# A decoder layer on one Trainium2 core: pooling, batch norm and gating as one program, logits from transposed features

### What does this kernel compute?

```python
# 1 recurrent block (norm, projection to 128, four layers of scan and MLP, norm, Wout), residual
x = x + conv_block(layernorm(x))
# 2 channel gate: n = layernorm(x), seen as channels x 256 positions; the context picks, for each channel,
#   its 154 "crucial" positions; max and mean over the crucial and over the other positions
z = conv1d(max_and_mean)                      # 7 taps, over the channels
z = sigmoid(relu(batchnorm(z)))               # two gates for each channel and batch
x = x + n * where(crucial, z[0], z[1])
# 3 mixture of 8 experts on n2 = layernorm(x): softmax of the two best of n2 @ gate_w, two 1024 x 1024 products
x = x + sum(p_e * (n2 @ expert_w[e]))
```

### What was edited?

- Pooling, batch norm and gating become one block, unrolled; the pooling steps go by batches: ACT's copies take 256 columns (`copies`, both rows of a batch), the transposes have four banks of their own. Row t is multiplied three rows ahead; pooling trails it by three rows (`LAG`).
- Rows 0 to 3 are multiplied in the recurrent stage. The bias is split into three bf16 parts (`split_bias`, DVE, slot 2), which stand in three partitions of `b_part`; `b_rows` holds ones there, and a bf16 matmul adds the bias within `products`. The accumulating transfers go.
- Logits: with gate_w as weights, PE multiplies T before gating (`first_part`, four groups of 512 tokens; three before the batch norm's matmuls, one behind them) and the gated T (`second_part`, 256 tokens a batch). The sums (8 experts by tokens) go by DVE to SBUF, by PE back to tokens by experts; DVE puts them together with the means and deviations of both norms and the gate's column sums. `forth` and `gate_logits` go.
- The multiplication by the gates is done in place in T; batch 0 on DVE, the others on POOL.
- The third norm runs on ACT (`normed`, Identity with scale and bias), with the bias from DVE (`back_shift`). Means and variances stay in `late`.
- SP issues all row loads, then stores; the expert loads wait for the last back-transposes and logits. The gate is loaded by one transfer instead of sixteen.

The core of the diff; the functions that it replaces stand above.

```diff
+RQ = KD
+x_in = [sem(f"x_in{u}") for u in range(RQ)]
+IN_EMBED = NT // RQ * 16
+b_split = sem("b_split")
+EARLY = 4
+def load_row(sp, t):
+    if t >= RQ + EARLY:
+        sp.wait_ge(x1_done, 2 * (t - RQ) + 2)
+    sp.dma_start(X[:, t, :], x2d[t * P:(t + 1) * P, :]).then_inc(x_in[t % RQ], 16)
+b_part = late[:, D:D + BANK].bitcast(BF16)
+b_rows = late[:, D + BANK:D + BANK + P // 2].bitcast(BF16)
+def products(pe, t):
             for n in range(2):
+        to = bank[2 + 2 * (t % 2) + n][:, :]
+        if t >= 2:
+            pe.wait_ge(x1_done, 2 * (t - 2) + n + 1)
+        nc.tensor.matmul(to, yn[:, t * P:(t + 1) * P], wout_t[:, cols], start=True, stop=False)
+        nc.tensor.matmul(to, b_rows, b_part[:, cols], start=False, stop=False)
+        pe.wait_ge(x_in[t % RQ], IN_EMBED + (t // RQ) * 16 + 16)
+        nc.tensor.matmul(to, ident[:, :], X[:, t, cols], start=False, stop=True).then_inc(o2_mm, 1)
...
+def rows(act, t):
...
+        def split_bias():
+            v_.tensor_copy(hi, bout_b).then_inc(b_split, 1)
+            hold(dve, b_split, 1)
+            v_.tensor_tensor(left, bout_b, hi, ALU.subtract).then_inc(b_split, 1)
+            hold(dve, b_split, 2)
+            v_.tensor_copy(mid, left).then_inc(b_split, 1)
+            v_.memset(b_part, 0.0).then_inc(b_split, 1)
+            v_.memset(b_rows, 0.0).then_inc(b_split, 1)
+            hold(dve, b_split, 5)
+            v_.tensor_tensor(left, left, mid, ALU.subtract).then_inc(b_split, 1)
...
+            v_.tensor_copy(b_part[0:1, :], hi[0:1, :]).then_inc(b_split, 1)
+            v_.tensor_copy(b_part[32:33, :], mid[32:33, :]).then_inc(b_split, 1)
+            hold(dve, b_split, 6)
...
+def first_part(pe, c, first, last):
+    if first == 0:
+        pe.wait_ge(t_set, (c + 1) * KD * GROUP // S)
+        pe.wait_ge(x1_done, 2 * (NT - 2) + c + 1)
+    for k in range(first, last):
+        mm = nc.tensor.matmul(bank[P1_SUMS[c]][0:E, :], gate[:, k, :], T[:, k, c * GROUP:(c + 1) * GROUP], start=(k == 0), stop=(k == KD - 1))
+    if last == KD:
+        mm.then_inc(p1_mm, 1)
...
+def gated_half(eng, b, n, wait):
+    wait(gmul, 2 * b + n + 1)
+    wait(p1_mm, b * S // GROUP + 1)
+    part = T[:, n * KU:(n + 1) * KU, b * S:(b + 1) * S]
+    return eng.tensor_tensor(part, part, gsel[b % 2][:, n * KU:(n + 1) * KU, :], ALU.mult)
...
+        for t in range(EARLY, NT):
+            load_row(sp, t)
...
+                sp.wait_ge(x2_done, 4 * b + 2 + h + 1)
+                sp.dma_start(out[t * P:(t + 1) * P, :], X[:, t, :]).then_inc(out_init, 16)
+                sp.wait_ge(ln_out, NT + t + 1)
+                sp.dma_start(x_nrm[t * P:(t + 1) * P, :], nring[h]).then_inc(nrm_st[h], 16)
...
+        sp.wait_ge(back_mm, 4 * B)
+        sp.wait_ge(l_mm, B)
+        for w in range(2):
+            sp.dma_start(wslot[:, w, :, :], expert_src(w)).then_inc(w_in_sem[w], 16)
...
+        for t in range(NT):
+            ln_pow(pool, 0, t)
...
+        for n in range(2):
+            gated_half(nc.gpsimd, 1, n, pool.wait_ge).then_inc(gm_done, 1)
+        for b in range(B):
+            if b + 2 < B:
+                for n in range(2):
+                    gated_half(nc.gpsimd, b + 2, n, pool.wait_ge).then_inc(gm_done, 1)
+            for h in range(CT):
+                ln_pow(pool, 1, b * CT + h)
...
+        def turned(t):
...
+            pe.wait_ge(ln_out, t + 1)
+            for j in range(KU):
+                if b > 0 and u == 0:
+                    pe.wait_ge(t_set, (b - 1) * KD + 2 * j + 2)
...
+        for t in range(NT + LAG + 1):
+            if t == 1:
+                turned(t)
+            if t >= 1 and t + LAG < NT:
+                products(pe, t + LAG)
+            if t != 1 and t < NT:
+                turned(t)
+            if NT - LAG <= t < NT + LAG:
+                c, part = divmod(t - (NT - LAG), 2)
+                first_part(pe, c, part * KU, (part + 1) * KU)
...
+        first_part(pe, 3, 0, KD)
...
+        def back(b):
...
+        def second_part(b):
...
+            for k in range(KD):
+                mm = nc.tensor.matmul(bank[P2_SUMS[b % 2]][0:E, 0:S], gate[:, k, :], T[:, k, b * S:(b + 1) * S], start=(k == 0), stop=(k == KD - 1))
+            mm.then_inc(l_mm, 1)
...
+        def second_turned(b):
...
+            pe.wait_ge(l_cp, b + 1)
...
+        first_turned(0)
+        first_turned(1)
+        nc.tensor.matmul(bank[P1_BANK][:, NT * E:NT * E + E], ones[:, :], g_part, start=True, stop=True).then_inc(gs_mm, 1)
+        for b in range(B):
+            back(b)
+            if b == 0:
+                first_turned(2)
+                first_turned(3)
+            else:
+                second_turned(b - 1)
+            second_part(b)
+        second_turned(B - 1)
...
+        for t in range(NT + LAG + 2):
+            b = (t - 2) // CT
+            if t >= 2 and t % CT == 0 and b < B:
+                copies(b, 0, KU)
+            if 0 <= t - LAG - 1 < UNITS:
+                sums(t - LAG - 1)
+            if t >= 2 and t % CT == 0 and b < B:
+                copies(b, KU, KD)
+            if t >= 1 and t + LAG < NT:
+                rows(act, t + LAG)
...
+        def gates_of(b):
...
+                wait_gated(act, b - 2, 1)
...
+        def normed(t):
+            h = t % CT
+            if t >= CT:
+                hold(act, nrm_st[h], (t // CT) * 16)
+            hold(act, ln_nb, t + 1)
+            a.activation(by_quarter[h], X[:, t, :].rearrange("p (k i a) -> p k i a", i=QK, k=KD), ACT.Identity,
+                         scale=rstd_of(1, t), bias=back_of(1, t)).then_inc(ln_out, 1)
...
+        gates_of(0)
+        gates_of(1)
+        for b in range(B):
+            if b + 2 < B:
+                gates_of(b + 2)
+            if b > 0:
+                for h in range(CT):
+                    normed((b - 1) * CT + h)
+        for h in range(CT):
+            normed((B - 1) * CT + h)
...
+        for t in range(NT + LAG + 1):
+            if t < NT:
+                hold(dve, x1_done, 2 * t + 2)
+                ln_stats(dve, 0, t)
+            if 0 <= t - LAG < UNITS:
+                crucial(t - LAG)
+            if t < NT:
+                normed(t)
+            if 0 <= t - LAG - 1 < UNITS:
+                maxima(t - LAG - 1)
...
+        v.tensor_tensor(avg[1], totals, avg[0], ALU.subtract).then_inc(av_set, 1)
...
+        def gathered(b):
...
+            hold(dve, l_mm, b + 1)
...
+            v.tensor_copy(by_expert2[b % 2], bank[P2_SUMS[b % 2]][0:E, 0:S]).then_inc(l_cp, 1)
...
+        first_sums(0)
+        first_sums(1)
+        for n in range(2):
+            gated_half(v, 0, n, lambda s_, c_: hold(dve, s_, c_)).then_inc(gm_first, 1)
+        def behind(b):
...
+        for b in range(B):
+            if b == 0:
+                first_sums(2)
+                first_sums(3)
+            residual(b)
+            if b > 0:
+                behind(b - 1)
+            stats(b)
+            if b == 1:
...
+        behind(B - 1)
+        then(v.tensor_tensor(shift, over_e(mean_all(1)), over_t(g_all), ALU.mult))
+        then(v.tensor_tensor(known, known, shift, ALU.subtract))
+        dve.wait_ge(l_tp, B)
+        then(v.tensor_tensor(known, known, bank[P2_BANK][:, 0:NT * E].rearrange("p (t e) -> p t e", e=E), ALU.add))
+        then(v.tensor_tensor(logits[:, :, :], known, over_e(rs_all(1)), ALU.mult))
```

More of the change, by code:

```diff
@@ L754, in _ @@
                 pe.wait_ge(yn1, FINAL)
-                for u in range(2):
-                    products(pe, 0, u)
+                pe.wait_ge(b_split, 12)
+                for t in range(EARLY):
+                    products(pe, t)
                 pe.wait_ge(off_set, 4)
-                nc.tensor.matmul(bank[0][:, 0:1], ones[:, :], off_any[:, 0:1], start=True, stop=True).then_inc(off_mm, 1)
+                turn_free()
+                nc.tensor.matmul(bank[TURN][:, 0:1], ones[:, :], off_any[:, 0:1], start=True, stop=True).then_inc(off_mm, 1)
             @block.scalar
@@ L895, in _ @@
                         prepare(p, step)
-                for u in range(2):
-                    rows(act, 0, u)
+                for t in range(EARLY):
+                    rows(act, t)
             @block.vector
@@ L1413, in in_late @@
             lo += n
+            assert lo <= D
             flat = late[:, lo - n:lo]
@@ L1453, in _, with copies @@
+                for b in range(B):
+                    back(b)
+                    if b == 0:
+                        first_turned(2)
+                        first_turned(3)
+                    else:
+                        second_turned(b - 1)
+                    second_part(b)
+                second_turned(B - 1)
             @block.scalar
             def _(act):
+                a = nc.scalar
+                def copies(b, first, last):
+                    for k in range(first, last):
+                        act.wait_ge(x1_tp, (CT * b + 1) * KU + k // 2 + 1)
```

(48 more changed lines are left out.)

501 lines of the change are left out of this document (167 added, 334 removed).

### What did one profiled run look like?

The page is one execution under the profiler, slowest core; times in us unless marked ns, Lnnn a source line. Parts: engine busy times, 40 slices in busy tenths (PEclk is TensorE's granted clock), DMA queues, the critical chain, the costliest instruction groups (busy, mean ns, idle before and its releaser), DMA issues. The chain is left out here.

```text
span 1225.2 us, 14339 instructions
## 1 busy us (share of the span) xinstructions
PE 1032.4 (84%) x3607; PEld 594.8 (49%) x3608; DVE 566.8 (46%) x1611; ACT 401.3 (33%) x1268; POOL 509.0 (42%) x679
## 2 busy tenths in 40 slices
PE   6786888888888486625994699999999999999995
PEld 6784444555445243325994444444444444444442
DVE  5626578888987768855766211121111211112110
ACT  2436777767764158745531000000000000000000
POOL 3825566655573132106630343343433344334441
PEclk9977999889988799856665599999999999999998
DMA  8310020100000477303557134536563637363432
GB/s 302 112 52 20 26 78 9 44 35 1 1 1 0 121 190 177 64 1 121 206 221 294 44 82 138 148 86 192 135 169 68 205 76 227 73 185 88 82 85 39
DMA packets 41006, 128.65 MB, mean 105 GB/s; under 512 B 6715, under 2 KB 9846, under 8 KB 40950
## 3 DMA queue, kind: packets, MB, share of 16 engines
q0 software_dynamic: 15120, 48.25, 18.7%
q1 hardware_dynamic: 25830, 79.77, 17.7%
HBM read 82.91 MB, written 36.70 MB: 98 GB/s over the span
## 5 line engine op out<-in xcount | busy, mean ns | idle before, releaser
L1923 PE MATMUL bank<-T,X 128*128 x1184 | 510.8, 594 | 13.9 <-DVE X L1961 10.8
L1923 PEld LDWEIGHTS bank<-T,X 128*128 128x128 f32 x1184 | 225.3, 191 | 298.8 <-issue 298.8
L1975 DVE TENSOR_SCALAR X<-bank,col_p 128x512 f32<-128x512 f32 x37 | 27.8, 751 | 409.6 <-PE bank L1923 409.6
L1941 ACT ACTIVATE X<-bank,col_p 128x512 f32<-128x512 f32 x37 | 25.4, 687 | 523.4 <-PE bank L1923 523.4
L1876 POOL DMA_INDIRECT X<-x_nrm,col_s x156 | 149.4, 958 | 98.6 <-DVE col_s L1966 51.4
L1885 POOL DMA_INDIRECT out_dram<-X,col_d x37 | 59.8, 1615 | 269.1 <-DVE X L1975 189.7
L441 POOL TENSOR_TENSOR T<-T 128x8 f32<-128x8 f32 x216 | 92.5, 428 | 16.3
L790 ACT ACTIVATE M<-X,T 128x256 bf16<-128x256 f32 x200 | 98.5, 496 | 0.0
L627 PE MATMUL bank<-nat,T 128*128 128x512 f32 x128 | 82.3, 790 | 12.2 <-ACT X L778 5.5
L450 POOL TENSOR_TENSOR rs<-ve,neg_half 128x4 f32<-128x4 f32 x36 | 38.4, 1067 | 98.6 <-DVE ve L933 98.5
L197 POOL TENSOR_TENSOR rs<-ve,neg_half 128x1 f32<-128x1 f32 x32 | 23.4, 730 | 122.5 <-DVE ve L193 122.5
(11 more groups left out here) (295 smaller groups left out, 1532.5 us busy)
## 6 DMA issues: line engine op xcount, KB each, us to landing
T<-in_L_ffn_expert_w_dram SPq DMA_DIRECT2D x8, 4096.0 KB, 17.6
out_dram<-X SPq DMA_DIRECT2D x17, 512.0 KB, 3.3
M<-in_x_dram SPq DMA_DIRECT2D x16, 512.0 KB, 7.8
X<-in_x_dram SPq DMA_DIRECT2D x16, 512.0 KB, 4.7
X<-late POOLq DMA_DIRECT2D x16, 512.0 KB, 5.9
x_nrm<-H SPq DMA_DIRECT2D x16, 512.0 KB, 2.6
T<-in_ctx_dram SPq DMA_DIRECT2D x9, 512.0 KB, 3.5
X<-x_nrm,col_s POOLq DMA_INDIRECT x156
```

The costliest lines, as they stand in the source:

```text
L1923: mm = nc.tensor.matmul(bank[2 * u + n][:, :], xgt[u][:, k, :], Tf[:, ds(odd * (KD * D) + (k * D + n * BANK), BANK)], start=(k == 0), stop ...
```

### How long did it take before?

| | |
|---|---|
| median of 3 runs | 1235.89 us (1234.11 to 1239.41) |
| profiled execution | 1227.29 us, span of the instructions 1225.2 us |
| mean granted PE clock | 0.888 |
| PE / DVE / ACT / POOL busy | 84% / 46% / 33% / 42% of the span |
| recurrent stage, pooling, batch norm | 429.2, 107.9 and 10.5 us |
| gating, routing, experts | 105.4, 37.0 and 535.2 us |

### What did the forecast say?

PE set the gating loop's pace; in pooling no engine was full, with about 22 us of stalls. Sum: 35.1 us less, 2.5 more, so 32.6: 1227.3 becomes 1194.7, the median 1203; own range 1192 to 1214, with rivals 1191 to 1225.

### Did it help?

The kernel now needs 1.5% less time.

The changed kernel takes 1210.58 us (median of 10 runs, 1206.24 to 1215.51) against 1236.4 us of the kernel before on the same chip (10 runs, 1217.59 to 1240.72): 25.8 us less. The ratio of the two kernels is 0.985 (95% interval 0.9804 to 0.9895), and it uses only runs within 1.5% of a kernel's fastest, four of the ten of the kernel before, whose mean lies 18.4 us above the changed kernel's. Forecast were 1203 us, 32.6 less, with 1191 to 1225 as the range. The profiled execution of the changed kernel took 1209.52 us around a span of 1207.5, so the two profiles differ by only 17.8 us. Why the medians differ by more than the profiles is the first question, and experiment 1 takes it up.

A forecast was written before the change was run, and what follows sets the result against it.

The forecast's parts named there:

- The split, 2.5 us net: Recurrent stage, slot 2: splitting the bias on DVE takes 8.7 us, of which 2.5 show (bounds 0 and 8.7).
- Pooling: Pooling stage: 5.6 us a row, with PE's row products ending last and starting the batch norm 8.6 us earlier.
- the wait at row 3: Pooling: DVE's first crucial pass stands after row 3's stats at 440.9 until ACT's copies end at 445.5.
- DVE's stalls: Pooling: DVE's stalls under 10 us in some 99 us, as a sign that the forecast is right.
- The bf16 product: Pooling on PE: a bf16 product of 512 columns takes 0.43 us, the middle between 0 and 0.86.
- Batch norm and the start of gating: Between pooling and loop: first matmuls 2.6 us, group 3 8.6 us, first residual at 545.7, 13.7 us earlier.
- The chain that closes: Gating loop: DVE's gathering, PE's turn, second part, back-transposes, last residual, hand-offs and back-shift sum to 7.8 us a batch.
- 8.2 a batch: Gating loop: period taken as 8.2 us against 10.31 before, above the 7.8 sum because other engines are close.
- rival 2: Gating loop: the clock changes within it; half-way 10.5 us a batch, 16 us plus 4 at the start: 1223; chance 0.13.
- The end: Gating block's end: ACT's two norms 2.4 us, then SP's last stores and loads 4.3; routing starts at 617.9 instead of 653.02.
- The clock rule: PE's clock: the skill says transposes do not count as busy; the forecast followed trace rows where transposes raised the clock.
- Rival 1: After the row products PE falls to 1.2 GHz and stays, transposes not raising it: 58 us, 1261, slower; chance 0.08.

The follow-up runs named there:

- experiment 1: Both kernels profiled again unedited (before 1239.63 us, changed 1211.83 us), plus changed-kernel variants with the bias split moved or left out (1185.03 to 1222.17 us).
- e4: Changed kernel with DVE's five small logit steps moved from batch 1 to behind the last batch; 1209.83 us.
- e7: Changed kernel with sums turned behind the next second part, five links last, one-input back-shift, and spare row early with expert loads in the routing's block; 1185.03 us.
- the filler: Changed kernel with 12 unread PE transposes in front of the turned sums from batch 3 on; 1210.38 us.
- experiment 4: Changed kernel with the third norm moved back from ScalarE to DVE, two passes a batch; 1217.99 us.

### Why the prediction came out as it did, point by point

- *The split, 2.5 us net.* The instructions took 7.1 us (forecast 8.7). In its slot the net price lies between 0.3 and 3.9 us, where I had taken 2.5; over the whole stage it is not settled. That the stage ahead of pooling moves by 10 us between two executions of one program was in no term: I took one profiled start, 429.3, as the kernel's own. The 6.8 us by which the start missed lie within that movement, and are nearly half of the gap between the forecast's 32.6 and the profiles' 17.8.
- *Pooling.* Row 5.65 (5.6), the wait at row 3 4.17 us (4.6), PE last with its 32 records in 13.8 us (13.9): 99.4 against 99.2. DVE's stalls I had put under 10 us; they came to 13.9 (83.2 us busy of the 97.1 until its last step). The bf16 product was taken too dear, 0.43 instead of 0.21 us, without effect, as DVE's own work of 5.35 us nearly fills the row. The Trainium skill's FP8 and Floating Point Precision (TensorE Precision Notes) counts 4 passes for true fp32, by which I had estimated 0.22 for one pass; the trace agrees, with 0.21 against 0.86.
- *Batch norm and the start of gating.* First matmuls 2.48 us (2.6), group 3 8.73 (8.6), first residual 15.7 us behind the batch norm's start (17.2).
- *The loop: the step that failed.* The chain that closes was named rightly, and the two batches at full clock took 7.57 us against 7.8 in the sum. In part that is luck, as two errors cancel: the back-transposes and residuals took 3.2 us of it (2.8 in the sum), since four residuals of 0.60 follow the first four transposes, and shift, gathering and turn with their hand-offs 0.8 (1.6). What failed is "8.2 a batch" with a clock near 1.00. Each of the other three batches behind batch 2 is 7.57 plus two terms that can be read off: a second part of 4.95 or 5.31 us instead of 3.62, and back-shifts of up to 1.89 us instead of 0.2 for a pair. For 9.26 it is 7.57 + 1.69; for 9.49, 7.57 + 1.69 + 0.23; for 10.67, 7.57 + 1.33 + 1.67 = 10.57. In all, with batch 1, slow second parts 7.6 us, held back-shifts 3.9, less 3.2 for five batches at 7.57 instead of 8.2: 8.3, by which the loop was longer (67.6 against 59.3). The account is good to a microsecond or so, as the links that POOL held up, 1.4 us by e4, are not in it. The first term is rival 2, the clock changing within the loop, at less than half of its 20 us; I had put PE's waits for DVE into the chain and not asked what they do to the clock. The second was in no bound: the shift and the links were priced by their size alone, with POOL multiplying beside them.
- *The end.* Norms on ACT 1.24 us each (1.2 taken). SP was last, as forecast, and issued for 3.7 us from its last normalized row on (4.3). Routing and experts 573.1 (572.2).
- *The clock rule.* The loop at 1.00 in e7 has transposes for a third of PE's work, and with the filler, transposes alone, two more second parts ran at full clock. That speaks with the earlier trace rows against the Trainium skill's rule weighed in the prediction, though no run here has transposes alone in such a loop. Rival 1 did not show: the second part of batch 1 had a clock of 0.54, but from the residual of batch 2 to that of batch 7 it was 0.82 to 1.00 in each batch.

Against the second profile of before, the sum was off by +2.6 us (30.0 against 32.6): the loop's 9.3 and the experts' 0.7 stand against a start that was 3.2 us, a pooling that was 2.6 and a first residual that was 1.5 us better. So the near hit against this profile and against the medians is in part luck: gains that were too small in the sum made up for a loop that was too short in it.

### What carries over to other kernels?

Where an engine waits inside a loop for the result of its own last step, put the next step's independent work ahead of the wait: here one moved line was worth 11 us, and the clock rose with it. Look for small DVE instructions with two SBUF inputs beside a long POOL instruction: here they took up to 2.4 us, the length of that instruction, and 0.2 to 0.3 in a form with a scalar operand or at a place where POOL rests. And profile the kernel before twice before taking a stage's start from it.

### What did the runs show of the hardware?

- A DVE instruction with two SBUF tensors waits for a running POOL multiplication to end: 2.43 us against 0.29 for 128 x 128, 2.19 against 0.16 for 128 x 1; the 128 x 1 step with one tensor and a scalar does not (0.2 us each beside a running one). The Trainium skill, SBUF — State Buffer (Who interferes with whom), states it: a DVE instruction with two SBUF inputs contends with a GpSimd instruction that reads SBUF, and one with at most one SBUF input, outside the 2-port modes, does not. The traces agree. The norm over 1024 elements (experiment 4) has one tensor input and took up to 2.85 us beside POOL instead of 0.81; by the same section of the Trainium skill a tensor_scalar can enter a 2-port mode and then contends, but which mode it ran in no row shows.
- The same program's recurrent stage took 10 us more in one profile than in another, with the granted clock at 0.84 instead of 1.00 in its slot 2; over this study, on several chips, the kernel before ran from 1216.8 to 1243.3 us.
- A bf16 product of 512 columns holds PE for 0.21 us, a pair of fp32 records for 0.86.
